# Value products of four heads at a time in a gated cross-attention and mixture-of-experts kernel

## The diff under test

The value products come in groups: `VALUE_SLOTS` gives the items that a step multiplies, two items of a pair of heads each (four heads) in steps 1+2 at 3, 3+4 at 5, 6+7 at 8 and 8+9 at step 0 of the next frame, and the late items 0 and 5 alone in steps 1 and 6. `probs` has four buffers in place of three; the maxima are negated in place, so `negmax` is gone. The turn of attn and its evacuation move from step 4 to 5, the output projection and the sums of the second norm from 5 to 6, the norm from 7 to 8; the turn of the maxima stays in step 5 but stands now right behind the turn of attn and ahead of the projection. Weight chunks are copied in steps 3, 4 and 8 in even frames (0, 3 and 7 before) and 0, 3, 4 and 8 in odd frames (0, 3, 6 and 8 before); frame 0 keeps 3, 5 and 8.

```diff
     W_CHUNK = 1024
     W_SCALE = 64.0
     PLACES = 8
+    PROBS = 4
     LEAD = 3
     EXPERTS_PER_LOAD = 8
     assert D == 256 and HD == 16 and 0 < S2 <= 32 and E == 8
...
                 mv1, rstd1 = sb("mv1", [P, T, 2]), sb("rstd1", [P, T])
                 xn = sb("xn", [P, 2, D])
                 xnT = xn
-                rowmax, negmax = sb("rowmax", [P, 2 * N_HEADS]), sb("negmax", [P, 2 * N_HEADS])
+                rowmax = sb("rowmax", [P, 2 * N_HEADS])
                 negmaxT = sb("negmaxT", [2 * N_HEADS, P], F16)
-                probs = sb("probs", [P, 3, 2, UT])
+                probs = sb("probs", [P, PROBS, 2, UT])
 
 
             with ExitStack() as es_route:
...
             return X_early[:, 2 * u:2 * u + 2, :] if u < 2 else X_late[:, 2 * u - 4:2 * u - 2, :]
 
         ITEMS = NPAIR + 2
+        VALUE_SLOTS = {0: (8, 9), 1: (0,), 3: (1, 2), 5: (3, 4), 6: (5,), 8: (6, 7)}
         FRAMES = range(U + 2)
 
         def live(u):
...
                    for e in range(E) for k in range(0, FC, 4)]
 
         SETUP_CHUNKS = 4
-        W_SLOTS = {u: ((0, 3, 7), (0, 3, 6, 8))[u % 2] if 0 < u < U else (3, 5, 8) if u == 0 else () for u in FRAMES}
+        W_SLOTS = {u: ((3, 4, 8), (0, 3, 4, 8))[u % 2] if 0 < u < U else (3, 5, 8) if u == 0 else () for u in FRAMES}
         w_steps = [(u, i) for u in FRAMES for i in W_SLOTS[u]]
         assert len(w_steps) == len(chunks) - SETUP_CHUNKS
         bias_at = {SETUP_CHUNKS - 1: 0, **{SETUP_CHUNKS + w_steps.index((u - 1, W_SLOTS[u - 1][0])): u for u in range(1, U)}}
...
                     if live(u):
                         g = ITEMS * u + i
                         act.wait_ge(s2_filled, g + 1)
-                        if g >= 3:
-                            act.wait_ge(pv_done, g - 2)
-                        nc.scalar.activation(probs[:, g % 3, :, :].rearrange("p a t -> p (a t)"), S2_BANKS[g % 2][:, :],
+                        if g >= PROBS:
+                            act.wait_ge(pv_done, g - PROBS + 1)
+                        nc.scalar.activation(probs[:, g % PROBS, :, :].rearrange("p a t -> p (a t)"), S2_BANKS[g % 2][:, :],
                                              ACT.Exp, scale=SCORE_SCALE).then_inc(exp_done, 1)
                     if u == 0 and i == 1:
                         weights_high(3)
...
                         act.wait_ge(q_filled, q_nth["logits", v])
                         nc.scalar.activation(Z[:, 2 * v:2 * v + 2, :].rearrange("p j e -> p (j e)"), Q_BANK[:, 0:2 * E],
                                              ACT.Exp, scale=-1.0).then_inc(q_free, 1)
-                    if i == 4 and live(u - 1):
+                    if i == 5 and live(u - 1):
                         v = u - 1
                         act.wait_ge(a_filled, a_nth["attnT", v])
                         if v >= 1:
...
 
             def reduce_maxima(v, n):
                 g = 2 * NPAIR * v + n
+                if n == 0 and v >= 1:
+                    dve.wait_ge(a_filled, a_nth["maxT", v - 1])
                 dve.wait_ge(s1_filled, g + 1)
                 nc.vector.reduce_max(rowmax[:, 2 * n:2 * n + 2],
                                      S1_BANKS[g % 2][:, 0:2 * S].rearrange("p (a s) -> p a s", a=2),
...
 
             def negate_maxima(v):
                 dve.wait_ge(rowmax_done, 2 * NPAIR * (v + 1))
-                if v >= 1:
-                    dve.wait_ge(a_filled, a_nth["maxT", v - 1])
-                nc.vector.tensor_scalar(negmax[:, :], rowmax[:, :], -1.0, None, ALU.mult).then_inc(negmax_done, 1)
+                nc.vector.tensor_scalar(rowmax[:, :], rowmax[:, :], -1.0, None, ALU.mult).then_inc(negmax_done, 1)
 
             def rank_experts(tiles):
 
...
                         weigh_values(1, Q_BANK).then_inc(q_free, 1)
                     if i == 4 and live(u + 3):
                         layernorm1(u + 3)
-                    if i == 5 and live(u - 1):
+                    if i == 6 and live(u - 1):
                         v = u - 1
                         dve.wait_ge(q_filled, q_nth["wo", v])
                         dve.wait_ge(x_biased, v + 1)
...
                                                        op0=ALU.mult, op1=ALU.add).then_inc(q_free, 1)
                         dve.wait_ge(q_free, q_nth["wo", v])
                         row_moments([x_unit(v)], stats, mv).then_inc(moments_made, 1)
-                    if i == 7 and live(u - 1):
+                    if i == 8 and live(u - 1):
                         v = u - 1
                         dve.wait_ge(rstd_made, v + 1)
                         dve.wait_ge(a_filled, a_nth["attnT", v])
...
                 if n >= 2:
                     pe.wait_ge(q_free, n - 1)
 
-            def softmax_v(g):
-
-                u, i = divmod(g, ITEMS)
-                kind, n = item_heads(i)
+            def softmax_v(u, items):
+
                 b = u // UNITS_PER_BATCH
-                pe.wait_ge(exp_done, g + 1)
-                if i == 0 and u == 0:
+                pe.wait_ge(exp_done, ITEMS * u + items[-1] + 1)
+                if items[0] == 0 and u == 0:
                     pe.wait_ge(v_made, 2)
-                if i % 5 == 0 and u >= 1:
-                    pe.wait_ge(pv_evac, 2 * u - 1 + i // 5)
-                for a in range(2):
-                    rhs = probs[:, g % 3, a, :]
-                    if kind == "pair":
-                        q, j = divmod(2 * n + a, 4)
-                        dst, lhs = PV_BANKS[q // 2][VC * j:VC * (j + 1), q % 2 * UT:(q % 2 + 1) * UT], v_a[b][:, 2 * n + a, :]
-                    else:
-                        dst, lhs = PV_BANKS[n][:, a * UT:(a + 1) * UT], v_b[b][:, 2 * n + a, :, :].rearrange("p j c -> p (j c)")
-                    ins = nc.tensor.matmul(dst, lhs, rhs, start=(i % 5 == 0 and a == 0), stop=(i % 5 == 4), skip_group_check=True)
-                ins.then_inc(pv_done, 1)
+                if items[0] % 5 == 0 and u >= 1:
+                    pe.wait_ge(pv_evac, 2 * u - 1 + items[0] // 5)
+                for i in items:
+                    kind, n = item_heads(i)
+                    for a in range(2):
+                        rhs = probs[:, (ITEMS * u + i) % PROBS, a, :]
+                        if kind == "pair":
+                            q, j = divmod(2 * n + a, 4)
+                            dst, lhs = PV_BANKS[q // 2][VC * j:VC * (j + 1), q % 2 * UT:(q % 2 + 1) * UT], v_a[b][:, 2 * n + a, :]
+                        else:
+                            dst, lhs = PV_BANKS[n][:, a * UT:(a + 1) * UT], v_b[b][:, 2 * n + a, :, :].rearrange("p j c -> p (j c)")
+                        ins = nc.tensor.matmul(dst, lhs, rhs, start=(i % 5 == 0 and a == 0), stop=(i % 5 == 4), skip_group_check=True)
+                ins.then_inc(pv_done, len(items))
 
             def max_scores(v, n):
 
...
             def turn_maxima(v):
                 a_use("maxT", v)
                 pe.wait_ge(negmax_done, v + 1)
-                nc.tensor.transpose(A_BANK[0:2 * N_HEADS, 0:P], negmax[:, :], ident[:, :]).then_inc(a_filled, 1)
+                nc.tensor.transpose(A_BANK[0:2 * N_HEADS, 0:P], rowmax[:, :], ident[:, :]).then_inc(a_filled, 1)
 
             turn_x(0)
             pe.wait_ge(wT_made, 2)
...
 
             for u in FRAMES:
                 for i in range(ITEMS):
-                    if i == 0 and live(u - 1):
-                        softmax_v(ITEMS * u - 1)
                     if live(u):
                         g = ITEMS * u + i
                         b = u // UNITS_PER_BATCH
...
                     maxima = [item for item in max_items(u, i) if live(item[0])]
                     for v, n in maxima[0:1]:
                         max_scores(v, n)
-                    if i >= 1 and live(u):
-                        softmax_v(ITEMS * u + i - 1)
+                    w = u if i else u - 1
+                    if i in VALUE_SLOTS and live(w):
+                        softmax_v(w, VALUE_SLOTS[i])
                     for v, n in maxima[1:2]:
                         max_scores(v, n)
                     if i == 0 and live(u - 2):
...
                         turn_values(0, A_BANK).then_inc(a_filled, 1)
                         q_use("outT", v)
                         turn_values(1, Q_BANK).then_inc(q_filled, 1)
-                    if i == 4 and live(u - 1):
+                    if i == 5 and live(u - 1):
                         v = u - 1
                         a_use("attnT", v)
                         pe.wait_ge(q_free, q_nth["outT", v])
...
                             for c in range(KC):
                                 ins = nc.tensor.transpose(A_BANK[:, (j * KC + c) * P:(j * KC + c + 1) * P], attn[:, j, c * P:(c + 1) * P], ident[:, :])
                         ins.then_inc(a_filled, 1)
-                    if i == 5 and live(u - 1):
+                    if i == 5 and live(u + 1):
+                        turn_maxima(u + 1)
+                    if i == 6 and live(u - 1):
                         v = u - 1
```

(2 more changed lines are left out.)

## The computation

```python
x = x + tanh(g_xattn[0]) * xattn(layernorm(x), ctx, ctx, mask, Wq, bq, Wk, bk, Wv, bv, Wo, bo)
x = x + tanh(g_ffn[0]) * ffn(layernorm(x), Wg, W1, b1, W2, b2)

# xattn: x is (2, 1024, 256), ctx (2, 154, 256), 16 heads of 16
score = einsum('bhqd,bhkd->bhqk', qh, kh) / sqrt(16)
attn = softmax(where(mask, score, -10000.0))
out = einsum('bhqk,bhkd->bhqd', attn, vh)       # then @ Wo.T + bo

# ffn: 8 experts, 256 -> 1024 -> 256, the best 2 of each token
G, I = top_k(sigmoid(xt @ Wg), 2)
y = einsum('enf,efd->end', gelu(xt @ W1[e] + b1), W2) + b2
out = einsum('ne,end->nd', combine(G, I), y)
```

## Baseline

| what | before |
|---|---|
| time, median of 3 runs | 500.06 us (498.24 to 500.44) |
| the profiled execution, its time and its span | 498.24 us, 496.5 us |
| TensorE busy (PE) | 420.1 us, 85% |
| VectorE busy (DVE) | 308.9 us, 62% |
| ScalarE busy (ACT) | 219.5 us, 44% |
| GpSimd busy (POOL) | 186.8 us, 38% |
| one unit, from 139.1 to 160.3 us: PE, DVE, ACT busy | 18.73, 15.78, 12.09 us of 21.20 us |
| the unit ahead of it, from 118.0 to 139.1 us: the same | 18.74, 17.44, 13.01 us of 21.10 us |
| stage of the experts, from 260 us: PE busy | 221.21 us of 240 us |
| load of a weight chunk (512 KB), from issue to landing, x32 | median 4.2 us |

### Its profile

The page is one execution under the profiler, slowest core; times in us unless marked ns, Lnnn a source line. Parts: engine busy times, 40 slices in busy tenths (PEclk is TensorE's granted clock), DMA queues, the critical chain, the costliest instruction groups (busy, mean ns, idle before and its releaser), DMA issues.

```text
span 496.5 us, 11071 instructions
## 1 busy us (share of the span) xinstructions
PE 420.1 (85%) x4040; PEld 324.4 (65%) x4040; DVE 308.9 (62%) x810; ACT 219.5 (44%) x553; POOL 186.8 (38%) x194
## 2 busy tenths in 40 slices
PE   5757868988989879862579999999999999999970
PEld 3523435554555445452279999999999999999960
DVE  4774787969868684588835555555555555565530
ACT  2243853655656556700044444444444444444420
POOL 8862721212222122200032545444445454444331
PEclk9885898999999999955569999999999999999995
DMA  7363443534454354302011223332222233333221
GB/s 214 84 187 103 120 150 98 174 115 135 140 146 124 97 170 134 127 0 50 0 56 34 46 45 48 51 52 50 46 44 44 47 49 50 53 47 47 24 27 17
DMA packets 35145, 40.25 MB, mean 81 GB/s; under 512 B 10431, under 2 KB 29747, under 8 KB 35091
## 3 DMA queue, kind: packets, MB, share of 16 engines
q0 software_dynamic: 12608, 27.48, 24.7%
q1 hardware_dynamic: 19953, 11.17, 8.0%
q10 hardware_dynamic: 2532, 0.89, 0.7%
HBM read 25.87 MB, written 9.50 MB: 71 GB/s over the span
## 4 chain that ended last, share of the span: by engine, by line
PE 66%; DVE 18%; issue 4%; DMA 4%; ACT 4%; ACTq 1%; POOL 1%; SPq 0%; POOLq 0%; DVEq 0%
PE bank L1242 7%; PE bank L1226 7%; PE bank L1227 7%; PE bank L1228 7%; PE bank L1243 6%; PE bank L1244 6%; PE bank L1005 6%; DVE rowmax L706 4%; PE bank L1043 3%; PE bank L1022 3%; PE bank L1152 3%; PE bank L1190 2%; PE bank L1027 2%; PE bank L1241 2%; DMA out_rows<-y_sb,scatter_tab 2%
## 5 line engine op out<-in xcount | busy, mean ns | idle before, releaser
L1226 PE MATMUL bank<-xh,W 128*128 128x128 f16 x624 | 121.7, 221 | 1.0 <-DVE xl L920 1.0
L1227 PE MATMUL bank<-xl,W 128*128 128x128 f16 x624 | 121.7, 221 | 0.0
L1228 PE MATMUL bank<-xh,W 128*128 128x128 f16 x624 | 121.7, 221 | 0.0
L631 ACT ACTIVATE h<-bank,b1T 128x128 f32<-128x128 f32 x312 | 89.1, 369 | 70.3 <-PE bank L1228 68.7
L451 POOL DMA_INDIRECT out_rows<-y_sb,scatter_tab x39 | 63.7, 1635 | 113.5 <-DVE y_sb L937 107.5
L1242 PE MATMUL bank<-W,hh 128*128 x312 | 85.5, 274 | 0.0
L1243 PE MATMUL bank<-W,hh 128*128 x312 | 85.0, 273 | 0.0
L1244 PE MATMUL bank<-W,hl 128*128 x312 | 85.0, 273 | 0.0
L928 DVE CAST hh<-h 128x512 f16<-128x512 f32 x78 | 34.1, 437 | 76.1 <-ACT h L631 76.1
L706 DVE TENSOR_REDUCE rowmax<-bank 128x2 f32<-128x308 f32 x128 | 57.2, 472 | 26.2 <-PE bank L1022 25.3
L1226 PEld LDWEIGHTS bank<-xh,W 128*128 x624 | 61.7, 99 | 4.4 <-DVE xl L920 1.4
(11 more groups left out here) (180 smaller groups left out, 671.5 us busy)
## 6 DMA issues: line engine op xcount, KB each, us to landing
W_stage<-in_L_ffn_W POOLq DMA_DIRECT2D x32, 512.0 KB, 4.2
xn_scratch<-attn SPq DMA_DIRECT2D x8, 256.0 KB, 2.2
qst<-qh SPq DMA_DIRECT2D x60, 32.0 KB, 3.0
X_late<-in_x SPq DMA_DIRECT2D x6, 256.0 KB, 7.3
out_rows<-X_late SPq DMA_DIRECT2D x6, 256.0 KB, 2.5
qst<-ql SPq DMA_DIRECT2D x28, 32.0 KB, 3.0
xg<-xn_scratch,gather_tab POOLq DMA_INDIRECT x39, 3.0
out_rows<-y_sb,scatter_tab POOLq DMA_INDIRECT x39, 3.9
```

The costliest lines, as they stand in the source:

```text
L631: ins = nc.scalar.activation(h32[s % 4][:, m * P:(m + 1) * P], H_BANKS[s % 4][:, m * P:(m + 1) * P], ACT.Gelu_apprx_tanh, scale=1.0 / W_SC ...
L1226: nc.tensor.matmul(dst, wh, xh[t % 3][:, cut], start=(c == 0), stop=False)
L1227: nc.tensor.matmul(dst, wh, xl[t % 3][:, cut], start=False, stop=False)
L1228: ins = nc.tensor.matmul(dst, wl, xh[t % 3][:, cut], start=False, stop=(c == KC - 1))
```

## On the chip

New time over old: 1.0127, so slower.

The changed kernel takes 505.97 us (median of 4 runs, 503.04 to 508.04), the kernel before 499.82 us beside it: ratio 1.0127, interval 1.0095 to 1.0159. It is slower by about 6 us, and its runs are spread wider (5 us against 2 us). The forecast was 495.5 us.

What follows compares the result with a forecast made beforehand. The prediction took the attention stage as bound by TensorE's in-order stream with short stalls; -0.6 us per odd and -0.7 us per even unit gave -4.5 us over seven units, hence 495.5 us, range 489.5 to 501.5 us.

Steps and rivals of the forecast that it cites:

- Four heads cost hardly less than two pairs: Value products: four heads take 1.11 us, a pair 0.62 us; four groups save 0.1 us each, with gaps 0.5 us a unit.
- The 1.3 us wait for attn goes: TensorE, attn turn a step later behind the second group of value products: most of the 1.3 us wait goes.
- The exponential after the query is no longer wanted at once: TensorE's wait of 0.78 us for the exponential delayed by query and weight work goes; counted as -0.8 us in odd units.
- The turn of the maxima waits 0.7 us, and 2 us in odd frames: turn_maxima behind the attn turn needs bank 4 evacuated first: wait of about 0.7 us, in odd units about 2 us.
- The late load behind it: Odd units, chunk slots 0 and 4 share a staging buffer: data land near 123.5 us, fifth exponential ends near 122.1 us.
- The sum: Per unit: odd -1.3 - 0.8 - 0.5 + 2.0 = -0.6 us; even -1.3 - 0.5 + 0.7 + 0.4 = -0.7 us.
- one of seven alike: The per-unit gain was taken over seven overlapped units, -4.5 us in all, with the expert stage unchanged.
- The rival: VectorE, steps 6 to 8: maxima 1 us behind in each unit, chunk wait met in full, 504 us; chance of slower 0.13.

## Looking back

### Why the prediction was wrong

**The cause of the measured outcome.** The kernel got about 6 us slower because TensorE waits more than it saves, and because it is granted half its clock in stretches where the kernel before has the full one. The clock is about half of the loss or more. The attention stage runs in frames, one for each unit of 256 tokens; in frames 2 to 7 the kernel before is never granted half the clock, and the changed one is at half clock in several stretches. The evidence is the changed kernel with useless products put into TensorE's waits. It has more work, the clock is at 1.00 in all six frames, and it takes 502.7 us instead of 506.0 us (ratios to the kernel before 1.0070, interval 1.0040 to 1.0099, against 1.0127, interval 1.0095 to 1.0159). With the chunks of the expert weights copied in their old steps, the same fills took the ratio from 1.0147 to 1.0045. So what the fills give back, which is taken here as the clock's share, is about half of the loss in the one pair and two thirds in the other; the intervals of each pair just touch.

The other cause is waiting. The change takes 1.7 to 2.0 us of TensorE's work out of a frame (18.57 us busy before and 16.86 us after in frame 2, 18.63 and 16.67 us in frame 4, all at full clock), but in its place TensorE waits: 24.5 us from 98 to 208 us, where the kernel before waits 12.9 us. The grouped products with the four buffers and the negation in place that they came with, and nothing else of the change, took 509.5 us (ratio 1.0193), so the loss comes with the part that was to save time. Which of these three does it was not tried apart; but the one wait that the negation in place could add, of VectorE for the turn of the maxima, is not among VectorE's waits in that trace, and there TensorE's wait for attn grew from 6.7 to 10.1 us (98 to 208 us), as no value product covered the division any more.

**What brings the low clock is open.** Some of the low stretches come behind long waits (2.23, 1.58 and 1.66 us in the changed kernel), but the length of a single wait doesn't tell. With the turn of the maxima moved behind the projection, half clock followed waits of 1.17 us in frames 2 to 4. The kernel before with the new chunk steps waited 1.73 us in one piece and kept 1.00, and so did the filled kernel at waits of 1.57 and 1.64 us.

**The rest of the loss** sits, in the trace of the filled kernel, in the odd frames. At full clock frames 2 and 4 take 20.10 us against 21.04 and 21.19 us before, but frames 3 and 5 take 22.08 and 21.09 us against 21.01 and 19.98 us, and frame 7 16.55 us against 14.79 us. In those odd frames ScalarE waits for chunks: 6.9 us in four waits between 96 and 213 us, where the kernel before waits 0.6 us in two. That the late chunk is the cause is argued from this and not shown: with the old chunk steps the filled kernel took 500.9 us, 1.8 us less with overlapping intervals, and had its long frames elsewhere. Frame 7 stays long with them as well (17.24 us), and why was not tried.

**Four heads cost hardly less than two pairs: wrong.** The prediction took a row of the kernel before with eight value instructions in 1.11 us for four heads side by side, and a saving of 0.1 us a group. The row, from 192.46 us, joined two pairs, and the second had to wait for its exponential. ScalarE of the kernel before at that time:

```profile
191.82 1.08 ACT L573 ACTIVATE probs<-bank 128x512 f32<-128x512 f32 x2
```

The first of these two exponentials released the first pair, the second ended at 192.90 us, in the middle of the 1.11 us. Four heads really side by side take 0.64 us, as long as one pair (0.62 us), which saves 0.6 us a group. The error was on the side of too small a gain: the term had 0.5 us a frame (its own 0.1 us a group and as much again in gaps would be 0.8 us), and TensorE's busy time fell by 1.7 to 2.0 us. The Trainium skill, page "TensorE: Matmul & The Clock Gate", section "Part 3: Packing small matmuls — row/col tiling", says that products in different tiles of the array run at the same time; 0.64 us for eight instructions agrees.

**The 1.3 us wait for attn goes: right in the main.** It fell from 6.7 to 1.5 us in 98 to 208 us; 0.3 to 0.6 us of it stay in most frames.

**The exponential after the query is no longer wanted at once: right there, wrong in sum.** The 0.78 us wait in step 9 is gone, but the groups in steps 3 and 5 want the exponential of the step before: 7.5 us of such waits, against 1.8 us. The sum had 0.4 us for it in even frames and nothing in odd ones; it is 0.6 us in frames 2 to 4, 1.3 and 1.1 us in frames 5 and 6, and 4.7 us in frame 7.

**The turn of the maxima waits 0.7 us, and 2 us in odd frames: right.** 0.69 us in even and 2.23 and 1.99 us in frames 3 and 5. The late load behind it came too: the copy waits 2.04 us for it in frame 3. The working was looser than the result: the low half of the chunk from 117.42 us on, its 1.22 us and the load of 4.2 us add up to 122.8 us, not to the 123.5 us that it gave.

**The step that failed.** It is the sum, which added and subtracted waits frame by frame. First, it had no term for the clock. By the changed against the filled kernel that term is 1.5 us in frame 3, up to 2.6 us in frame 7, and 5.2 us in all up to the end of frame 7 (217.42 against 212.19 us). The filled trace is of that kernel's fastest execution; the medians give 3.3 us. Second, it took the new waits far too small. In odd frames it had them 0.1 us shorter in all (-1.3 - 0.8 + 2.0 us); in frame 3 TensorE's idle time grew from 2.28 to 5.25 us, with 1.4 us for row maxima (0.2 us before), 0.6 us for an exponential and 0.6 us still for attn beside the 2.2 us that were foreseen. So at full clock (the filled kernel) frames 3 and 5 are 1.1 us longer, not 0.6 us shorter. Third, it took the last frame as one of seven alike, where it lost 4.35 us.

The even frames came out near the 0.7 us that were forecast (0.46, 1.09 and 0.39 us shorter), but by luck: in frame 4 the work shrank by 1.96 us where the sum had 0.5 us, and the idle time grew by 0.87 us where it had 0.2 us less.

**The rival** named was VectorE falling 1 us behind with the maxima in each unit and the chunk wait met in full, at 504 us. The chunk wait was met in full. The waits for maxima grew by 2.0 us in all from 98 to 208 us (6.4 us against 4.4 us), with VectorE busy no longer than before (308.9 us in both). The time was near that rival's, but about half of the loss was the clock, which it didn't have.

**Open.** The executions of most regrouped kernels are spread over 4 to 10 us (with the maxima behind the projection over 1.6 us), those of the kernel before over 3 us. Each kernel was traced once, but every execution's mean clock is known. The grouped products alone had 0.883 in the fastest execution (506.81 us) and 0.866 in the slowest (513.82 us). The filled kernel, whose traced execution was its fastest (499.68 us), had 0.918 to 0.922 in the five up to 502.06 us and 0.906 to 0.911 in the five from 503.35 to 505.98 us. So the slower executions had the lower clock; where in the kernel they lost it wasn't seen.

### What to carry to other kernels

Work taken off an engine that waits for others turns in part into wait, and on TensorE the thinner stream can cost a second time, in the clock of what follows. So before taking work out of TensorE's stream, look at whether that work was what covered the latency of another engine (here the value product in the step of the attn turn), add up the waits of the new order and not only those that go, and put a term for half clock beside the sum, as an open risk: here the length of the longest wait did not tell where it would fall. And a row of a timeline that joins several instructions may hide a wait between them: compare its time with the start of each one, or with what released them, before taking it as a price.

### What the runs showed of the hardware

- Four f32 products with 32 weight columns each, into the four column groups, take 0.64 us together; two take 0.62 us. Single instructions stay at 391 ns.
- In the changed kernel half clock came with single waits of 1.58 to 2.23 us, but not after one of 1.99 us; with the maxima behind the projection it followed waits of 1.17 us. The kernel before waits at most 1.37 us in one piece in frames 2 to 7 and keeps 1.00, and so it does with the new chunk steps and a wait of 1.73 us. Ahead of these frames, after a wait of 2.85 us at 74.2 us, the kernel before too is at half clock for about 3 us.
- f16 products of 256 columns that nobody reads, 18 to 27 in each of frames 2 to 7, kept the clock there at 1.00 (0.97 in frame 7 with the old chunk steps). The kernel was 3.3 us (new chunk steps) and 5.5 us (old ones) faster by the medians.
- The four value instructions of a late item (v_b) take 1.03 us at a granted clock of 1.00 and 1.69 us in a stretch partly at 0.50, and the eight of the projection 1.89 and 2.83 us.
